# Two transposes of a quantised feed-forward moved from TensorE to transposing DMAs

## The diff under test

- ScalarE rounds x and h with the plain constant `MAGIC`. A new pass (`narrow_x`, `narrow_h`, the latter in two halves) subtracts it and writes the integers as fp16, packed, into the first bytes of the same rows.
- SyncE turns the packed rows with a transposing DMA straight into `xT` and `hT` (`turn_x`, `turn_h` are now its operations): 32 of 128x512 and 64 of 128x1024 fp16.
- TensorE's turns of x and h and ScalarE's copies out of the bank (`take_x`, `take_h`) are gone, and `t_ps` has six uses a group in place of twelve.
- The next writers of `xc` and `h` (`centre`, `silu`) and the readers of `xT` and `hT` (`gate`, `down`) wait for the transposing DMA. VectorE's write of `d_scale` has a new wait for `finish` of the group before.
- The written orders of all engines, the number of stages in fill, loop and drain, and the stage in which an operation stands are new. The orders of one stage are shown for SyncE, TensorE and ScalarE.

```diff
@@ -32,7 +32,7 @@
 MAGIC16 = MAGIC + 0x6600
 LN_EPS, RMS_EPS, Q_EPS, QP = 1e-5, 1e-6, 1e-5, 127.0
 CONSTS_SET = 9
-FIRST, FIRST_FULL, LAST_FULL, LAST = 5, 6, 13, 16
+FIRST, FIRST_FULL, LAST_FULL, LAST = 5, 7, 10, 16
 
 
 def win(t, offset, *dims):
@@ -69,15 +69,12 @@
 
 
 G = [Stage(n) for n in range(GROUPS)]
-BANK_USES = [("k1", 1), ("b0", 3), ("h1a", 5), ("h1b", 5), ("q0", 1), ("b1", 3), ("x0", 3), ("q1", 1),
-             ("h0a", 4), ("h0b", 4), ("k0", 0), ("x1", 3)]
+BANK_USES = [("k0", 0), ("k1", 0), ("b0", 2), ("q0", 0), ("b1", 2), ("q1", 0)]
 
 FILL_USES = [("k0", 0), ("k1", 0), ("q0", 0), ("q1", 0), ("k0", 1), ("b0", 0), ("k1", 1), ("q0", 1), ("b1", 0),
-             ("k0", 2), ("q1", 1), ("b0", 1), ("k1", 2), ("x0", 0), ("q0", 2), ("x1", 0), ("k0", 3), ("b1", 1),
-             ("k1", 3), ("q1", 2), ("x0", 1), ("q0", 3), ("q1", 3), ("h0a", 0), ("h0b", 0), ("x1", 1), ("k0", 4)]
...
@@ -193,7 +190,8 @@
         bank_taken = sem("bank_taken")
 
         silu_done, sq_done, hi_done = (sem(n) for n in ("silu_done", "sq_done", "hi_done"))
-        x_rounded, h_rounded, m_centred, m_squared = (sem(n) for n in ("x_rounded", "h_rounded", "m_centred", "m_squared"))
+        x_rounded, x_narrowed, h_rounded, m_centred, m_squared = (sem(n) for n in ("x_rounded", "x_narrowed", "h_rounded", "m_centred", "m_squared"))
+        h_narrowed, h_turned, x_turned = sem("h_narrowed"), *([sem(f"{n}{i}") for i in range(2)] for n in ("h_turned", "x_turned"))
         f_norm = sem("f_norm")
 
         f_stat, f_mean, f_biased, mul_done, red_done = (sem(n) for n in ("f_stat", "f_mean", "f_biased", "mul_done", "red_done"))
@@ -231,6 +229,14 @@
 
         def h_tile(s, lag, t):
             return of_tile(h, s, lag, t)
+
+        def narrow_half(rows, half):
+
+            return rows[:].bitcast(F16)[:, half * I:half * I + I // 2]
+
+        def narrow_row(rows):
+
+            return rows[:].bitcast(F16)[:, 0:L]
 
         def low_half(rows, c):
 
@@ -339,6 +345,21 @@
                         wait_alone(sp, bank_taken, bank_use(s, lag + 1, f"b{t}") + 1, loads_passed)
                     sp.dma_start(res_rows[:, t, :], rows).then_inc(res_in[t], 16)
 
+            def turn_h(s, lag, t, half):
+                if s.has(lag):
+                    wait_alone(sp, h_narrowed, s.count(2 * TILES, lag, 2 * t + half + 1), loads_passed)
+
+                    wait_alone(sp, d_done, s.count(2 * TILES, lag, 2 * t - 1 + half), loads_passed)
+                    sp.dma_start_transpose(hT[:, half * (IB // 2):(half + 1) * (IB // 2), :],
+                                           narrow_half(h_tile(s, lag, t), half)).then_inc(h_turned[half], 16)
+
+            def turn_x(s, lag, t):
+                if s.has(lag):
+                    wait_alone(sp, x_narrowed, s.count(TILES, lag, t + 1), loads_passed)
+
+                    wait_alone(sp, u_full, s.count(STEPS, lag + 1, NCH * (t + 1)), loads_passed)
+                    sp.dma_start_transpose(xT[t][:], narrow_row(xc[t])).then_inc(x_turned[t], 16)
+
             def store(s, lag, t):
                 if s.has(lag):
                     rows = dram_rows(out, s, lag, t)
...
@@ -348,32 +369,47 @@
 
             def fill():
 
-                load_kernel(); load_ctx(G[0], 0, 0); load_ctx(G[0], 0, 1); load_q(G[0], 0, 0); load_q(G[0], 0, 1)
-                store_kernel(); load_weight(0, 0); load_toep(G[0], 0, 0); load_toep(G[0], 0, 1); load_weight(0, 1)
-                load_weight(0, 2); load_weight(0, 3); load_ctx(G[1], 0, 0); load_toep(G[0], 0, 2); load_gates()
-                load_toep(G[0], 0, 3); load_residual(G[0], 0, 0); load_q(G[1], 0, 0); load_weight(1, 0)
...
+                load_ctx(G[8], 0, 0)
 
             def stage(s):
 
-                store(s, 5, 0); load_ctx(s, 0, 0); load_residual(s, 2, 1); load_q(s, 0, 1); load_ctx(s, 0, 1)
-                load_toep(s, 1, 0); load_toep(s, 1, 1); store(s, 5, 1); load_q(s, -1, 0); load_toep(s, 1, 2)
-                load_residual(s, 1, 0); load_toep(s, 1, 3)
+                load_toep(s, -1, 3); load_residual(s, -1, 1); turn_x(s, 0, 0); turn_h(s, 1, 0, 0); load_ctx(s, -3, 1)
+                turn_h(s, 1, 0, 1); load_toep(s, -2, 0); load_toep(s, -2, 1); store(s, 2, 0); turn_x(s, 0, 1)
+                store(s, 2, 1); load_toep(s, -2, 2); turn_h(s, 1, 1, 0); turn_h(s, 1, 1, 1); load_residual(s, -2, 0)
+                load_ctx(s, -4, 0); load_q(s, -4, 0); load_q(s, -4, 1)
 
             def drain():
 
-                load_residual(G[15], 0, 1); store(G[12], 0, 0); store(G[12], 0, 1); store(G[13], 0, 0)
-                store(G[13], 0, 1); store(G[14], 0, 0); store(G[14], 0, 1); store(G[15], 0, 0); store(G[15], 0, 1)
+                store(G[15], 0, 0); store(G[15], 0, 1)
 
             fill()
             run_stages(sp, stage)
@@ -436,29 +472,10 @@
                         last = nc.tensor.transpose(t_ps[:, n * P:(n + 1) * P], src, ident[:])
                     last.then_inc(bank_full, 1)
 
-            def turn_x(s, lag, t):
-                if s.has(lag):
-                    bank(s, lag, f"x{t}")
-
-                    pe.wait_ge(x_rounded, s.count(TILES, lag, t + 1))
-                    for n in range(KB):
-                        last = nc.tensor.transpose(t16_ps[:, n * P:(n + 1) * P], low_half(xc[t], n * P), ident16[:])
-                    last.then_inc(bank_full, 1)
-
-            def turn_h(s, lag, t, half):
-                if s.has(lag):
-                    bank(s, lag, f"h{t}{'ab'[half]}")
-
-                    pe.wait_ge(h_rounded, s.count(TILES, lag, t + 1))
-                    for n in range(IB // 2):
-                        c = (half * (IB // 2) + n) * P
-                        last = nc.tensor.transpose(t16_ps[:, n * P:(n + 1) * P], low_half(h_tile(s, lag, t), c), ident16[:])
-                    last.then_inc(bank_full, 1)
-
             def down(s, lag, t, half):
                 if s.has(lag):
 
-                    bank_emptied(pe, s, lag, f"h{t}{'ab'[half]}")
+                    pe.wait_ge(h_turned[half], s.count(16 * TILES, lag, 16 * (t + 1)))
                     if half == 0:
                         if s.turn is None and s.num - lag == 0 and t == 0:
 
@@ -473,7 +490,7 @@
                     t, c = divmod(j, NCH)
                     if c == 0:
 
-                        bank_emptied(pe, s, lag, f"x{t}")
+                        pe.wait_ge(x_turned[t], s.count(16, lag, 16))
                     if s.turn is None and s.num - lag == 0 and j == 0:
 
...
+                gate(G[1], 0, 7); up(G[1], 0, 7); turn_q(G[4], 0, 1)
 
             def stage(s):
 
-                turn_k(s, 1, 1); gate(s, 4, 4); down(s, 5, 0, 1); up(s, 4, 4); gate(s, 4, 5); turn_back(s, 3, 0)
-                conv(s, 2, 2); turn_h(s, 5, 1, 0); up(s, 4, 5); conv(s, 2, 3); turn_h(s, 5, 1, 1); down(s, 5, 1, 0)
-                gate(s, 4, 6); turn_q(s, 1, 0); down(s, 5, 1, 1); turn_back(s, 3, 1); conv(s, 2, 4); up(s, 4, 6)
-                conv(s, 2, 5); turn_x(s, 3, 0); gate(s, 4, 7); up(s, 4, 7); turn_q(s, 1, 1); gate(s, 3, 0)
-                conv(s, 2, 6); up(s, 3, 0); conv(s, 2, 7); turn_h(s, 4, 0, 0); gate(s, 3, 1); up(s, 3, 1)
-                turn_h(s, 4, 0, 1); gate(s, 3, 2); down(s, 4, 0, 0); turn_k(s, 0, 0); conv(s, 1, 0); up(s, 3, 2)
-                turn_x(s, 3, 1); gate(s, 3, 3); up(s, 3, 3); conv(s, 1, 1)
+                gate(s, 3, 0); conv(s, 2, 6); gate(s, 3, 1); up(s, 3, 0); conv(s, 2, 7); up(s, 3, 1); gate(s, 3, 2)
+                down(s, 4, 0, 0); turn_k(s, 0, 0); up(s, 3, 2); gate(s, 3, 3); conv(s, 1, 0); turn_k(s, 0, 1)
+                conv(s, 1, 1); down(s, 4, 0, 1); up(s, 3, 3); turn_back(s, 2, 0); gate(s, 3, 4); conv(s, 1, 2)
+                conv(s, 1, 3); up(s, 3, 4); down(s, 4, 1, 0); down(s, 4, 1, 1); turn_q(s, 0, 0); gate(s, 3, 5)
+                up(s, 3, 5); turn_back(s, 2, 1); gate(s, 3, 6); up(s, 3, 6); conv(s, 1, 4); conv(s, 1, 5)
+                gate(s, 3, 7); up(s, 3, 7); turn_q(s, 0, 1)
 
             def drain():
...
@@ -620,22 +631,21 @@
                     wait(act, mul_done, s.count(GH, lag + 2, TH * (t + 1)))
                     take_in(of_tile(qT, s, lag, t))
 
-            def take_x(s, lag, t):
-                if s.has(lag):
-                    turned_in_bank(act, s, lag, f"x{t}")
-
-                    wait(act, u_full, s.count(STEPS, lag + 1, NCH * (t + 1)))
-                    nc.scalar.activation(xT[t][:].rearrange("p k n -> p (k n)"), t16_ps[:, 0:L],
-                                         ACT.Copy, bias=-LOW16).then_inc(bank_taken, 1)
-
-            def take_h(s, lag, t, half):
-                if s.has(lag):
-                    turned_in_bank(act, s, lag, f"h{t}{'ab'[half]}")
-
-                    wait(act, d_done, s.count(2 * TILES, lag, 2 * t - 1 + half))
-                    n = IB // 2
-                    nc.scalar.activation(hT[:, half * n:(half + 1) * n, :].rearrange("p a b -> p (a b)"),
-                                         t16_ps[:, 0:n * P], ACT.Copy, bias=-LOW16).then_inc(bank_taken, 1)
```

(150 more changed lines are left out.)

323 lines of the change are left out of this document (118 added, 205 removed).

## The program it belongs to

```python
def _L0_xattn_ref(k, v, q, ssm_kernel, D, head_dim):          # k = v = ctx, (16, 256, 512); 32 heads of 8
    kv = einsum('bhil,bhjl->bijhl', k_, v_)
    y = irfft(rfft(kv, n=2 * L) * rfft(ssm_kernel, n=2 * L), n=2 * L)[..., :L]      # causal convolution along l
    out = y + kv * D
    return einsum('bijhl,bhil->bjhl', out, q_)                # back to (16, 256, 512)

def _L0_ffn_ref(x, w_gate, w_up, w_down, ln_weight):
    # bit_linear: rows of x rounded to 8 bits by their own maximum, weights rounded to -1, 0, 1
    h = silu(bit_linear(x, w_gate)) * bit_linear(x, w_up)     # 512 -> 2048
    h = rms_norm(h, ln_weight)
    return bit_linear(h, w_down)                              # 2048 -> 512

x = x + tanh(g_xattn) * _L0_xattn_ref(ctx, ctx, layernorm(x), ssm_kernel, D, 8)
x = x + tanh(g_ffn) * _L0_ffn_ref(layernorm(x), w_gate, w_up, w_down, ln_weight)
```

## Where the time went without the edit

| what | value |
|---|---|
| time, median of 3 runs (lowest to highest) | 737.45 us (736.63 to 738.01) |
| the profiled execution: its own time, its span | 735.94 us, 733.9 us |
| PE busy | 699.2 us, 95% |
| DVE busy | 642.4 us, 88% |
| ACT busy | 566.2 us, 77% |
| POOL busy | 559.5 us, 76% |
| DMA queue: packets, bytes, share of 16 engines | 40,528, 83.08 MB, 41.6% |
| TensorE clock granted | full in all 40 slices |

### Its profile

How to read it: one execution, slowest core, us unless ns; L and a number is a source line. 1 busy time by engine, 2 the same in 40 slices (tenths; PEclk the granted TensorE clock), 3 DMA queues, 4 the chain that set the end, 5 groups by cost and what they waited for, 6 DMA issues and landing times.

```text
span 733.9 us, 15265 instructions
## 1 busy us (share of the span) xinstructions
PE 699.2 (95%) x4678; PEld 508.0 (69%) x4678; DVE 642.4 (88%) x1528; ACT 566.2 (77%) x964; POOL 559.5 (76%) x529
## 2 busy tenths in 40 slices
PE   3688999999999999999999999999999999999995
PEld 2678868777777767777777767777776777667543
DVE  1699959798998999999999999999899999898972
ACT  4679999887877777786777877786778778767884
POOL 5758489997879788787969878787978888784551
PEclk9999999999999999999999999999999999999999
DMA  7898675254342525244242514344243523221101
GB/s 194 253 281 266 196 201 193 54 135 108 93 131 66 130 63 138 72 114 114 77 125 71 141 45 134 93 101 128 61 128 86 144 56 84 77 73 44 28 18 43
DMA packets 40575, 83.66 MB, mean 114 GB/s; under 512 B 2672, under 2 KB 2672, under 8 KB 39632
## 3 DMA queue, kind: packets, MB, share of 16 engines
q1 hardware_dynamic: 40528, 83.08, 41.6%
HBM read 74.52 MB, written 8.55 MB: 113 GB/s over the span
## 4 chain that ended last, share of the span: by engine, by line
PE 90%; ACT 4%; DVE 3%; issue 1%; DMA 1%; POOL 0%; SPq 0%; DVEq 0%; POOLq 0%; ACTq 0%
PE y_ps L507 34%; PE d_ps L468 15%; PE u_ps L483 15%; PE g_ps L483 15%; PE t_ps L455 4%; PE t_ps L413 4%; PE t_ps L436 2%; PE d_ps L404 1%; DVE prod L867 1%; PE t_ps L445 1%; ACT wu L599 1%; ACT out_rows L592 1%; DMA ctx_rows<-in_ctx_dram 1%; DVE prod L882 0%; DVE oT L902 0%
## 5 line engine op out<-in xcount | busy, mean ns | idle before, releaser
L507 PE MATMUL y_ps<-kv_hi,toep 128*128 128x288 f32 x1280 | 290.8, 308 | 7.4 <-DVE prod L890 7.4
L1204 POOL TENSOR_TENSOR kv_lo<-kv,kv_hi 128x1152 fp32r<-128x1152 f32 x64 | 172.1, 2689 | 74.4 <-ACT kv_hi L711 74.4
L507 PEld LDWEIGHTS y_ps<-kv_hi,toep 128*128 128x128 f32 x1280 | 213.3, 189 | 18.8 <-issue 12.7
L507 PE MATMUL y_ps<-kv_lo,toep 128*128 128x288 f32 x640 | 189.4, 296 | 0.0
L1180 POOL TENSOR_TENSOR h<-h,wln 128x512 f32<-128x512 f32 x128 | 162.1, 1284 | 20.4 <-ACT sq_junk L690 20.4
L902 DVE TENSOR_REDUCE oT<-prod 128x256 f32<-128x2048 f32 x64 | 145.8, 2278 | 0.1
L483 PE MATMUL g_ps<-wg,xT 128*128 128x512 f16 x512 | 131.5, 379 | 0.9 <-ACT h L703 0.9
L483 PE MATMUL u_ps<-wu,xT 128*128 128x512 f16 x512 | 131.9, 380 | 0.0
L1193 POOL TENSOR_TENSOR kv<-kT 128x1024 f32<-128x1024 f32 x64 | 122.7, 1917 | 10.2 <-ACT kT L606 10.1
L963 DVE TENSOR_TENSOR h<-u_ps,h 128x512 f32<-128x512 f32 x128 | 88.1, 688 | 39.4 <-PE u_ps L483 24.4
L507 PEld LDWEIGHTS y_ps<-kv_lo,toep 128*128 128x128 f32 x640 | 121.4, 190 | 1.3
(11 more groups left out here) (111 smaller groups left out, 984.9 us busy)
## 6 DMA issues: line engine op xcount, KB each, us to landing
toep<-kernel_rows SPq DMA_DIRECT2D x64, 512.0 KB, 5.3
ctx_rows<-in_ctx_dram SPq DMA_DIRECT2D x32, 256.0 KB
q_rows<-in_x_dram SPq DMA_DIRECT2D x32, 256.0 KB
res_rows<-in_x_dram SPq DMA_DIRECT2D x32, 256.0 KB
out_dram<-out_rows SPq DMA_DIRECT2D x32, 256.0 KB
h<-in_L_ffn_w_up_dram SPq DMA_DIRECT2D x4, 1024.0 KB, 11.3
h<-in_L_ffn_w_down_dram SPq DMA_DIRECT2D x4, 1024.0 KB, 4.8
wu<-in_L_ffn_w_gate_dram SPq DMA_DIRECT2D x2, 1024.0 KB, 9.5
```

What stands on the lines that cost most here:

```text
L507: last = nc.tensor.matmul(dst, r[:, part, (NB - 1 - d) * P:(NB - d) * P], data[:, c:c + w], start=(d == 0 and m == 0), stop=(d == k and m ...
L1204: nc.gpsimd.tensor_tensor(kv_lo[u % 2][:], kv[u % 2][:], kv_hi[u % 2][:].bitcast(F32), ALU.subtract).then_inc(lo_done, 1)
```

## Measured

Faster: a run takes 2.5% less time than it did.

The changed kernel took 719.55 us (median of 4 runs, 717.6 to 719.87) against 737.46 us before (736.63 to 738.01): a ratio of 0.9753, 95% interval 0.9733 to 0.9772, so 18 us less. The profiled execution took 719.26 us, with a span of 717.5 us.

The account below looks back on a forecast made before the run. The prediction took TensorE to bound the steady state, busy for all 41.60 us of a stage. From 737.45 us it took 22 us for the stages and added 3 us for the drain: 718 us, range 703 to 765 us.

Parts of the forecast that it names:

- The work taken off TensorE: Whole kernel: turns cost 0.46 us per half of h, 0.24 us per tile of x; 37 us, or 2.3 us a stage.
- VectorE was expected to hold the stage near 40.2 us: Steady state: VectorE's 38.82 us against TensorE's 39.3 us leaves almost no slack; waits between them keep the stage near 40.2 us.
- Sixteen stages at 1.4 us, 22 us in all: Stages: 1.4 us saved in each of 16 stages, 22 us in all.
- The drain was expected to cost some 3 us: Drain: single-buffered hT makes last tiles wait for a 4 to 5 us transfer, some 3 us more.
- The slack of 8.7 us for the tightest turn: Steady state, second half of h's second tile: about 8.7 us between the product freeing hT and the one reading it.
- the strongest way to a slower kernel: Every stage: a half of h takes 12 us queued, four fill 48 us; about 800 us; slower overall had chance 0.28.
- The forecast of 800 us for this way: Whole kernel, if transposing transfers are far slower: about 48 x 16 + 30 = 800 us with fill and drain.
- it stays well under the bound: Steady state: ScalarE, busy 31.77 us of 41.60 us before, makes as many passes over as many elements.

## Afterwards

### Why the prediction was right, and which of its terms were off

The main cause: TensorE set the pace before (41.7 us of work in a 41.7 us stage, where a stage runs from one group's first output to the next group's) and still does (39.51 us of 39.51 us). The 40 transposes of x and h that it no longer does per group are the gain. When the changed kernel was given 40 useless transposes per group on TensorE, with all else as changed, its stage went back to 41.6 us and its time to 743.65 us, 0.6% above the kernel before. The eleven stages between the second and the thirteenth group's output took 457.5 us with them, 457.3 us in the kernel before and 437.8 us as changed. So freed TensorE time is worth about 23 us, and what the new scheme costs in the fill and the drain takes about 5 us of it back. The sum is the measured 18 us (737.46 to 719.55 us).

**The work taken off TensorE** was priced at 0.46 us for a half of h and 0.24 us for a tile of x, 2.3 us a stage and 37 us in all. A full stage fell from 41.7 to 39.5-40.0 us, and putting the transposes back brought it to 41.6 us again. So the price per stage was nearly right, 2.2 us in the shortest full stages. The 37 us, sixteen times this price, were not to be had whole: between the first output of the second and of the thirteenth group (VectorE's `finish`, the write of `out_rows`), 457.3 us became 437.8 us, 19.5 us less in eleven stages, or 1.8 us each. The fill gave only 1.1 us, since TensorE waited 2.9 us for hT at its end, with the clock at half for 3.4 us behind it, and the end of the kernel cost time.

**VectorE was expected to hold the stage near 40.2 us**, because 38.8 us of its work stood against 39.3 us of TensorE's. This step failed: in the full loop there were no such waits between the two. Of the eleven stages nine took 39.5 to 40.0 us (one early stage took 41.85 us, in which TensorE waited 1.0 us for hT and 0.8 us for the Toeplitz matrix), TensorE never waited for VectorE between 190 and 640 us, and with 2 us less VectorE work a stage was 39.50 us in place of 39.51 us. An engine 97% busy cost nothing in the stage here. It is near, though: with 1.73 us less TensorE work in place of that, a stage fell by only 0.5 us, to 39.03 us, and TensorE waited for VectorE and for hT. Which of the two would bound the next change was not separated.

**Sixteen stages at 1.4 us, 22 us in all**, came near the 20.6 us by which the changed kernel was ahead at the thirteenth group's first output, and that is luck: two errors cancel. The gain per stage was larger (1.7 to 2.2 us in nine stages), the stages that have it fewer (eleven from the second group's first output to the thirteenth's). The 19.5 us there and the 1.1 us of the fill make the 20.6 us.

**The drain was expected to cost some 3 us**, for a transfer of 4 to 5 us in place of 1.5 us of TensorE's turn and ScalarE's copy. From the thirteenth group's first output to the last one the kernel took 83.8 us in place of 79.6 us, 4.2 us more, and the parts of it are others. The transfer itself was overestimated: a half of h landed in 3.3 us (median), 2.7 us in the drain. There are two such waits, and not one: TensorE waited 1.88 and 2.97 us for hT ahead of the last two tiles' products with hT (`down`), 4.9 us in all, where it had waited 2.2 us for ScalarE's copies; that is 2.6 us more. It idled 2.3 us more elsewhere, mostly waiting for VectorE. The clock took 1.7 us: behind the second wait the granted clock fell from 2.4 to 1.2 GHz for 3.4 us, and the last 16 matmuls took 5.31 us in place of 3.62 us. The turns that TensorE no longer did gave 2.4 us back. The forecast had neither the clock nor the idle time elsewhere.

What makes the clock fall is not fully settled. With the two waits filled by useless matmuls it stayed at 2.4 GHz, the last `down` took 3.63 us, and the kernel 716.76 us beside 719.74 us, with intervals that overlap. But with VectorE's work lighter and a wait of 2.96 us left unfilled, the clock stayed up too. The Trainium skill (TensorE: Matmul & The Clock Gate, Part 1: The HAM clock gate) describes a gate that passes half of the clock pulses to an array that has not been busy. The traces agree in part: half clock came behind waits of 2.9 us and more in the changed kernel, and behind one of 2.20 us where only an eighth of h was turned, but not behind one of 2.96 us with VectorE's work lighter.

**The slack of 8.7 us for the tightest turn** held. From 290 to 640 us TensorE waited for hT once, for 0.4 us. That is also why the strongest way to a slower kernel, a half of h taking 12 us in the queue in every stage, did not come: it took 3.3 us (median). It was not absurd. The DMA engines' share rose by half, from 41.6% to 62.5%, and the case came up once, at the end of the fill: a half of h issued at 167.56 us took 10.1 us to land while the DMA engines' share was 1.16 (the last number but one below), against 0.64 in a full stage, and the wait of 2.9 us that ended at 177.75 us was for it.
```profile
167.00:178.00 11.00, 8.10 (x50) 5.73 (x49) 10.42 (x21) 9.35 (x19) 9.03 (x10) 1.00 1.16 176
```
The forecast of 800 us for this way took 30 us for fill and drain. The kernel before has 72 us outside sixteen stages of 41.6 us, so the same sum would give 840 us.

**The chain of waits misleads about the transfers.** It puts 4% of the span on hT, 26 us in four pieces. TensorE itself waited 9.2 us for hT in the whole kernel, 7.8 us of it in the three waits of 2.90, 1.88 and 2.97 us. With seven eighths of each turn of h left out from the second group on, the kernel took 714.88 us, about 5 us less than as changed, and the stages from the fourth group on stayed at 39.4 to 39.9 us. The chain steps through one of several paths that end nearly together.

**ScalarE** swapped a copy out of PSUM for a narrowing pass of the same size: 1,022 ns became 1,047 ns for 128x1024, and its whole busy time rose by 1.5 us. In a full stage it has 32.0 us of work in 39.5 us. As predicted, it stays well under the bound.

### What to carry to other kernels

When one engine is 100% busy in the steady state, price the work taken off it stage by stage; here it paid nearly its own price (2.2 us of 2.3 us in the shortest stages), even with a second engine 97% busy beside it. Count it only over the full stages, and take fill and drain separately. A latency that the loop hides comes out in the drain, once per dependent step (twice here), and it can come out a second time as a halved TensorE clock behind the wait (1.7 us here).

### What the runs showed of the hardware that was not expected

- The transposing DMAs of this kernel moved their bytes at about half the rate of its plain ones. The transposes added 20.98 MB, 84,992 packets under 512 B, and 62.5% x 717.5 - 41.6% x 733.9 = 143 us of all 16 engines, or 147 GB/s; the 83.08 MB before took 305 us, 272 GB/s. The difference also holds what the plain transfers lost beside the new ones, so 147 GB/s is an estimate from below, and the small packets were not separated from the transposing. The Trainium skill (Advanced Engine Details and Errata, X-Bar Transpose (TRN2)) expects 350 to 400 GB/s, about 90% of a plain copy. Here the fraction is nearer 54%, among other transfers in the same queue, and the measurement decides.
- The latency of a transposing DMA hardly depended on its size here: 2.6 us median for 128 columns, 3.3 us for 1,024. The last wait for hT fell by only 0.8 us with the short turns. Splitting a half of h into several transfers was not tried.
- Each one also holds the issuing queue longer: 1.25 us in SyncE's timeline, against 0.62 to 0.65 us for a plain transfer of 256 KB.
- TensorE's clock can halve behind short waits in mid-kernel. In the changed kernel it did after waits of 4.26 us in the fill, 2.90 us near 178 us, and 2.97 us in the drain, each time for 3.4 us. The length of the wait does not decide it alone: with VectorE's work lighter the clock stayed at 2.4 GHz after waits of 2.72 us near 178 us and 2.96 us in the drain, and with short turns of h it halved after 2.20 us.
